# Cross-attention plus gated FFN: eleven fp32r-split down products in batch 1 instead of seven, three split buffers, four more clips on ScalarE

## Chip, cores and metric

One core of one Trainium2 chip. The metric is the device time of the kernel in microseconds (us), the median of its runs. Engines are called PE (TensorE), DVE (VectorE), ACT (ScalarE), POOL (GpSimd) and SP (SyncE, which issues most DMAs).

## The reference, cut to what matters

A cross-attention block and then a top-4-of-16 mixture of gated experts, for 2 batches of 512 tokens of width 128. Only the second half is touched by the change:

```python
logits = xn @ wg + bg                          # 16 experts, top 4, softmax -> gate_full
h = einsum('th,ehd->etd', xn, w1) + b1         # "up": 128 -> 256 for every expert
a = minimum(h[..., ::2], LIMIT)                # even half
b = clip(h[..., 1::2], -LIMIT, LIMIT)          # odd half
s = a * sigmoid(ALPHA * a) * (b + 1.0)
y = einsum('eti,eih->eth', s, w2) + b2         # "down": 128 -> 128 for every expert
t = einsum('eth,te->th', y, gate_full)
return x + t
```

Every expert is computed for all tokens and weighted with its gate, so there are 2 x 16 = 32 expert steps.

## The kernel before, in words

After the attention the kernel runs 32 steps n = 16 b + e (batch b, expert e). All 512 tokens of a batch are the columns of one tile, features are the partitions. Each engine has its own program, written out by hand, with semaphores between them; an engine runs its program strictly in that order. The work of a step n:

- PE `up(n)`: an odd half (into bank 2 or 3, `HB[n % 2]`) and then an even half (into bank 5 or 4, `HA[n % 2]`). Each half is three fp32r products, L1166, L1167 and L1170, because weight and input are split into a high and a low fp32r part. The odd half of n waits until the clip of n-2 has read its bank, the even half until the gelu of n-2 has.
- ACT `activate(n)` (L868): the gelu of the even half, into `ge`.
- The clip of the odd half, into `bt`: on DVE one instruction (`upper`, L651), or, for the n listed in `ON_SCALAR`, on ACT two Relus in a row (L877, L880). Before, batch 1 has 20, 24 and 28 on ACT.
- DVE `gated(n)` (L664 or L668): clip times gate, into `pg`; the gates of all tokens come by DMA in a ring of 8.
- DVE `product(n)` (L678): `sg` = gelu times `pg`. It waits for `ge` and `pg` of n.
- PE `down(n)`, issued after `up(n + 3)`: either one fp32 product (L1218), or, for the n listed in `THREE`, three fp32r products (L1209, L1211, L1214). For these ACT first casts `sg` to fp32r (`high_product`, L896, into `sgh`), and DVE subtracts that from `sg` (`low_product`, L692, into `sgl`); the weights w2 are split once in the same way (`high_down` on ACT, L889; `low_down` on DVE, L684). All downs of a batch add up in one PSUM bank.

The DVE program of a step is `upper(n)`, then `gated(n-1)` if the clip of n-1 was on ACT in batch 1 (`LATE`), `product(n-1)`, `low_product(n-2)` if n-2 is in `THREE`, and `gated(n)` if n is not in `LATE`. The ACT program of a step in batch 1 is the clip (if listed), `activate(n)`, then `high_product(n-1)` if n-1 is in `THREE`. Between steps 17 and 19 ACT also copies the finished sum of batch 0 out of its bank (`sum0`, L970, waits for the last down of batch 0) and makes the residual term of batch 1 in four instructions (`bases(1)`, L825).

At the end DVE makes the last product in two halves (L772), adds the residual to the accumulated bank (L779, after down 30), and adds the last down to it (L783).

Of the kernel before, what the change touches and what calls it, by code (L numbers as in the profile page):

```python
# [36 lines left out]
N = T * P  # L37
D = 128
# [9 lines left out]
E = 16  # L48
I = 128
# [30 lines left out]
NORM_STEPS = ((0, 0, T // 2), (0, T // 2, T), (1, 0, T))  # L80
STEPS = B * E
RING = 8
ON_SCALAR = (0, 2, 3, 4, 6, 7, 10, 11, 20, 24, 28)
ON_VECTOR = tuple(n for n in range(STEPS) if n not in ON_SCALAR)
HALVES = (slice(0, N // 2), slice(N // 2, N))
SHIFTS = (0, 1, 3, 2, 4, 5, 6, 7)
GH, GH2, GL = SQ, 2 * SQ, 3 * SQ
LATE = tuple(n for n in ON_SCALAR if n > E)
THREE = tuple(range(E, STEPS - 3, 2))
Q = 4  # L90
QUADS = E // Q


def build(nc, x, first, later, ctx, rows, b2, w1, w2, b1, out):
    gate_rows = nc.dram_tensor("gate_rows", (E, B, N), FP32).ap()
    st = ExitStack()
    with st:  # L97
        def sb(name, shape, dt=FP32):
            return st.enter_context(nc.sbuf_tensor(name, shape, dt))

        def sem(name):
            return st.enter_context(nc.semaphore(name))
# [13 lines left out]
        w2_sb = sb("w2_sb", [I, E, D])  # L116
# [35 lines left out]
        o_sb = sb("o_sb", [D, B, N])  # L152
        with nc.sbuf_tensor("pr", [P, B, G, N], FP32) as pr:
            pass
        w2h = sb("w2h", [I, E // 2, D], FP32R)
        w2l = sb("w2l", [I, E // 2, D], FP32R)
        sgh = [sb(f"sgh{s}", [I, N], FP32R) for s in range(2)]
        sgl = [sb(f"sgl{s}", [I, N], FP32R) for s in range(2)]
        den = sb("den", [P, N])
        rc = sb("rc", [P, NB, HG])  # L160
        rs = sb("rs", [D, N])
# [35 lines left out]
        NS = 4  # L197
# [3 lines left out]
        sg = [sb(f"sg{s}", [I, N]) for s in range(NS)]  # L201
# [22 lines left out]
        ACC = bank[0:2]  # L224
# [10 lines left out]
        w2_in = [sem(f"w2_in{q}") for q in range(QUADS)]  # L235
# [35 lines left out]
        w2h_made = sem("w2h_made"); w2l_made = sem("w2l_made"); sgh_made = sem("sgh_made"); sgl_made = sem("sgl_made")  # L271
# [3 lines left out]
        down_done = sem("down_done"); sum0_made = sem("sum0_made")  # L275
# [187 lines left out]
        def _(dve):  # L463
# [190 lines left out]
            def gated(n):  # L654
# [16 lines left out]
            def product(n):  # L671


                dve.wait_ge(ge_made, n + 1)
                dve.wait_ge(pg_made, n + 1)
                if n >= NS:
                    dve.wait_ge(down_done, n - NS + 1)
                nc.vector.scalar_tensor_tensor(sg[n % NS][:], ge[n % NS][:], GELU_AT_LIMIT, pg[n % 2][:],  # L678
                                               ALU.min, ALU.mult).then_inc(sg_made, 1)

            def low_down(h):
                dve.wait_ge(w2h_made, h + 1)
                at = slice(h * Q, (h + 1) * Q)
                nc.vector.tensor_tensor(w2l[:, at], w2_even[:, at], w2h[:, at].bitcast(FP32), ALU.subtract  # L684
                                        ).then_inc(w2l_made, 1)

            def low_product(n):
                i = THREE.index(n)
                dve.wait_ge(sgh_made, i + 1)
                if i >= 2:  # L690
                    dve.wait_ge(down_done, THREE[i - 2] + 1)
                nc.vector.tensor_tensor(sgl[i % 2][:], sg[n % NS][:], sgh[i % 2][:].bitcast(FP32),  # L692
                                        ALU.subtract).then_inc(sgl_made, 1)

            def step(n):
                if n in ON_VECTOR:
                    upper(n)
                if n - 1 in LATE:
                    gated(n - 1)
                product(n - 1)  # L700
                if n - 2 in THREE:
                    low_product(n - 2)
                if n not in LATE:
                    gated(n)
# [47 lines left out]
            step(4)  # L752
            step(5)
            low_down(0)
            step(6)
            low_part(2)
# [5 lines left out]
            find(1)  # L762
            step(10)
            weigh(1)
            for n in range(11, STEPS):
                step(n)

            dve.wait_ge(ge_made, STEPS)
            dve.wait_ge(pg_made, STEPS)
            dve.wait_ge(down_done, STEPS - NS)  # L770
# [17 lines left out]
        def _(act):  # L788
# [14 lines left out]
            def query(i):  # L803
                b, cols, _, qw = QUERY_STEPS[i]
                act.wait_ge(q_psum, i + 1)
                nc.scalar.activation(qT[:, b, cols], qw[:, cols], ACT.Identity, bias=par("bq")).then_inc(q_made, 1)

            def keep_x1(i):
                _, lo, hi = NORM_STEPS[i]
                act.wait_ge(stats2_made, hi)  # L810
                nc.scalar.copy(x1[:, 0, lo:hi], WO[0][i][:, lo * P:hi * P].rearrange("p (t c) -> p t c", c=D)
                               ).then_inc(x1_kept, 1)
# [58 lines left out]
            def upper(n):  # L871

                i = ON_SCALAR.index(n)
                act.wait_ge(hb_psum, n + 1)
                if n >= NS:
                    act.wait_ge(pg_made, n - NS + 1)
                nc.scalar.activation(bt[n % NS][:], HB[n % 2][:], ACT.Relu, bias=lmb[:, n % E:n % E + 1],  # L877
                                     scale=-1.0).then_inc(below_made, 1)
                act.wait_ge(below_made, i + 1)
                nc.scalar.activation(bt[n % NS][:], bt[n % NS][:], ACT.Relu, bias=two_l[:], scale=-1.0  # L880
                                     ).then_inc(above_made, 1)

            def high_down(h):
                act.wait_ge(ov_psum, B)
                act.wait_ge(den_psum, 3)
                act.wait_ge(w2_in[2 * h], 16)
                act.wait_ge(w2_in[2 * h + 1], 16)
                at = slice(h * Q, (h + 1) * Q)
                nc.scalar.copy(w2h[:, at], w2_even[:, at]).then_inc(w2h_made, 1)  # L889

            def high_product(n):
                i = THREE.index(n)
                act.wait_ge(sg_made, n + 1)
                if i >= 2:
                    act.wait_ge(down_done, THREE[i - 2] + 1)
                nc.scalar.copy(sgh[i % 2][:], sg[n % NS][:]).then_inc(sgh_made, 1)  # L896

            def step(n):
                if n in ON_SCALAR and n > E:
                    upper(n)  # L900
                activate(n)
                if n in ON_SCALAR and n < E:
                    upper(n)
                if n - 1 in THREE:
                    high_product(n - 1)
# [50 lines left out]
            high_part(2)  # L956
            step(7)
            step(8)
            for n in range(9, 13):
                step(n)  # L960
            bases(0)
            step(13)
# [19 lines left out]
        def _(pe):  # L982
# [218 lines left out]
            def down(n, last=False):  # L1201
                b, e = divmod(n, E)
                if b == 0 and e % Q == 0:
                    pe.wait_ge(w2_in[e // Q], 16)
                if n in THREE:
                    i = THREE.index(n)
                    pe.wait_ge(w2l_made, e // (2 * Q) + 1)
                    pe.wait_ge(sgh_made, i + 1)
                    nc.tensor.matmul(ACC[b][:], w2h[:, e // 2], sgh[i % 2][:], start=False, stop=False,  # L1209
                                     skip_group_check=True)  # L1210
                    nc.tensor.matmul(ACC[b][:], w2l[:, e // 2], sgh[i % 2][:], start=False, stop=False,  # L1211
                                     skip_group_check=True)
                    pe.wait_ge(sgl_made, i + 1)
                    nc.tensor.matmul(ACC[b][:], w2h[:, e // 2], sgl[i % 2][:], start=False, stop=False,  # L1214
                                     skip_group_check=True).then_inc(down_done, 1)
                    return
                pe.wait_ge(sg_made, n + 1)
                nc.tensor.matmul(ACC[b][:], w2_sb[:, e], sg[n % NS][:], start=False, stop=last,  # L1218
                                 skip_group_check=True).then_inc(down_done, 1)
# [6 lines left out]
                             stop=True).then_inc(kv_psum, 1)  # L1226
# [90 lines left out]
                down(n, last=n == STEPS - 2)  # L1317
            for i, cols in enumerate(HALVES):
                pe.wait_ge(bt_made, len(ON_VECTOR))
                pe.wait_ge(sg_made, STEPS + i)  # L1320
                nc.tensor.matmul(LAST[i][:, cols], w2_sb[:, E - 1], sg[(STEPS - 1) % NS][:, cols], start=True,
                                 stop=True).then_inc(down_done, 1)
# [45 lines left out]
```

## Time and profile before

| | |
|---|---|
| median of 3 runs | 110.63 us (110.31 to 110.73) |
| the profiled execution | 110.05 us, of which the traced span is 107.5 us |
| granted TensorE clock, mean over the span | 0.997 of 2.4 GHz |
| busy shares of the span | PE 94%, DVE 90%, ACT 62%, POOL 40% |

The time of an execution holds some 2.5 us around the span of its trace. Busy shares are averages over the whole kernel; the change lies in the last 45 us, so the rows below are read by stage.

### The profile page before, as it was taken

To read this page: it belongs to the slowest core of one execution; us is meant where nothing else is said; L and a number is where in the kernel's file an instruction comes from. 1 tells how busy PE (TensorE), PEld (TensorE's weight loads), DVE (VectorE), ACT (ScalarE), POOL (GpSimd) and SP (SyncE) were. 2 spreads that over 40 slices of the span, in tenths; PEclk is the share of its full clock that TensorE was granted. 3 is DMA by queue.
4 is the path that set the end of the run, shared out by engine and by line. 5 is a ranking of instruction groups with operands and counts; after the bars stand their busy time and mean duration, and the time that the engine had idled before them with its cause. 6 is when DMAs were issued, how large, how long until landed. Compare 5 with 4: busy or idle time off the path is not lost. (4 is left out here: it accounts for less than half of the span.)

```text
span 107.5 us, 1581 instructions
## 1 busy us (share of the span) xinstructions
PE 101.1 (94%) x434; PEld 65.9 (61%) x434; DVE 96.6 (90%) x227; ACT 66.8 (62%) x124; POOL 42.5 (40%) x62
## 2 busy tenths in 40 slices
PE   5999999889998999999999999999999999999990
PEld 2363455538483866677666666767687776876630
DVE  1798998997899999999999999999899979989991
ACT  3243587797979586994489634248963884486200
POOL 2375999795089998994460000005000000000000
PEclk9999999999999999999999999999999999999998
DMA  2989991000002877414200007997327420000002
GB/s 83 298 205 261 309 358 47 3 0 0 0 0 60 287 267 299 158 43 118 55 6 3 0 12 229 250 281 241 115 78 228 145 98 0 0 0 0 0 0 98
DMA packets 8759, 12.46 MB, mean 116 GB/s; under 512 B 1120, under 2 KB 4240, under 8 KB 8752
## 3 DMA queue, kind: packets, MB, share of 16 engines
q1 hardware_dynamic: 8464, 12.08, 36.5%
q10 hardware_dynamic: 288, 0.30, 0.8%
q8 instruction: 3, 0.05, 0.2%
q14 instruction: 4, 0.03, 0.1%
HBM read 11.79 MB, written 0.59 MB: 115 GB/s over the span
## 5 line engine op out<-in xcount | busy, mean ns | idle before, releaser
L868 ACT ACTIVATE ge<-bank,b_sb 128x512 f32<-128x512 f32 x32 | 21.7, 683 | 16.2 <-PE bank L1170 16.1
L1166 PE MATMUL bank<-xh,w1h 128*128 128x512 f32 x64 | 31.6, 494 | 0.0
L1170 PE MATMUL bank<-xlo,w1h 128*128 128x512 f32 x64 | 25.3, 395 | 0.0
L1167 PE MATMUL bank<-xh,w1l 128*128 128x512 f32 x64 | 25.2, 394 | 0.0
L1218 PE MATMUL bank<-sg,w_sb 128*128 128x512 f32 x48 | 24.7, 598 | 0.3 <-DVE sg L678 0.2
L678 DVE SCALAR_TENSOR_TENSOR sg<-ge,pg 128x512 f32<-128x512 f32 x31 | 22.5, 727 | 0.8
L651 DVE TENSOR_SCALAR bt<-bank,b1p 128x512 f32<-128x512 f32 x21 | 15.6, 744 | 1.5 <-PE bank L1170 1.5
L1166 PEld LDWEIGHTS bank<-xh,w1h 128*128 128x128 f32 x64 | 12.1, 188 | 6.7 <-issue 4.0
L1167 PEld LDWEIGHTS bank<-xh,w1l 128*128 128x128 f32 x64 | 12.1, 189 | 5.1 <-issue 3.4
L378 POOL TENSOR_TENSOR w1l<-w_sb,w1h 128x256 fp32r<-128x256 f32 x16 | 14.4, 928 | 0.2
L1170 PEld LDWEIGHTS bank<-xlo,w1h 128*128 128x128 f32 x64 | 12.0, 188 | 2.9
L668 DVE SCALAR_TENSOR_TENSOR pg<-bt,gates 128x512 f32<-128x512 f32 x20 | 13.6, 682 | 0.0
L1218 PEld LDWEIGHTS bank<-sg,w_sb 128*128 128x128 f32 x48 | 8.8, 189 | 3.8 <-DVE sg L678 1.4
L459 POOL TENSOR_TENSOR o_sb<-sum,baseT 128x512 f32<-128x512 f32 x1 | 1.5, 1488 | 18.2 <-ACT sum L970 18.2
L877 ACT ACTIVATE bt<-bank,lmb 128x512 f32<-128x512 f32 x11 | 7.5, 682 | 1.5 <-PE bank L1170 1.5
L880 ACT ACTIVATE bt<-bt,two_l 128x512 f32<-128x512 f32 x11 | 8.0, 723 | 0.4
L359 POOL TENSOR_TENSOR mxd<-mx,pk 128x512 fp32r<-128x512 f32 x7 | 7.6, 1112 | 0.1
L664 DVE SCALAR_TENSOR_TENSOR pg<-bt,gates 128x512 f32<-128x512 f32 x9 | 7.2, 802 | 0.0
L986 PE MATMUL bank<-warm 128*128 128x512 bf16 x15 | 5.7, 511 | 1.2 <-DVE warm L706 1.2
L896 ACT CAST sgh<-sg 128x512 fp32r<-128x512 f32 x7 | 4.3, 620 | 3.5 <-DVE sg L678 3.4
L817 ACT ACTIVATE pr<-bank 128x512 f32<-128x512 f32 x8 | 4.3, 596 | 2.6 <-PE bank L1031 2.6
L848 ACT CAST w1h<-w_sb 128x256 fp32r<-128x256 f32 x16 | 5.6, 426 | 0.0
(136 smaller groups left out, 148.1 us busy)
## 6 DMA issues: line engine op xcount, KB each, us to landing
gates<-gate_rows SPq DMA_DIRECT2D x29, 256.0 KB, 3.8
w_sb<-in_w SPq DMA_DIRECT2D x4, 512.0 KB, 6.9
w_sb<-in_w SPq DMA_DIRECT2D x4, 256.0 KB, 7.2
x_sb<-in_x SPq DMA_DIRECT2D x1, 256.0 KB, 3.5
out<-o_sb SPq DMA_DIRECT2D x1, 256.0 KB, 3.5
out<-o_sb SPq DMA_DIRECT2D x2, 128.0 KB, 1.8
cx<-in_ctx ACTq DMA_DIRECT2D x1, 160.0 KB, 3.1
pk<-in_first SPq DMA_DIRECT2D x1, 148.5 KB, 2.9
```

The lines of the kernel that those rows point to most:

```text
L359: nc.gpsimd.tensor_tensor(mxd[:, g].rearrange("p (n t) -> p n t", t=SQ), mx[:, b, g].unsqueeze(2).to_broadcast([P, NB, SQ]), par("token_ma ...
L378: nc.gpsimd.tensor_tensor(w1_of(w1l, e), w1_of(w1_sb, e), w1_of(w1h, e).bitcast(FP32), ALU.subtract).then_inc(w1l_made, 1)
L651: nc.vector.tensor_scalar(bt[n % NS][:], HB[n % 2][:], b1p[:, n % E:n % E + 1], LIMIT + 1.0, ALU.add, ALU.min).then_inc(bt_made, 1)
L668: nc.vector.scalar_tensor_tensor(pg[n % 2][:], bt[n % NS][:], 1.0 - LIMIT, weights[:], ALU.max, ALU.mult).then_inc(pg_made, 1)
L678: nc.vector.scalar_tensor_tensor(sg[n % NS][:], ge[n % NS][:], GELU_AT_LIMIT, pg[n % 2][:], ALU.min, ALU.mult).then_inc(sg_made, 1)
L868: nc.scalar.activation(ge[n % NS][:], HA[n % 2][:], ACT.Gelu_apprx_sigmoid, bias=b1_sb[:, n % E:n % E + 1]).then_inc(ge_made, 1)
L877: nc.scalar.activation(bt[n % NS][:], HB[n % 2][:], ACT.Relu, bias=lmb[:, n % E:n % E + 1], scale=-1.0).then_inc(below_made, 1)
L880: nc.scalar.activation(bt[n % NS][:], bt[n % NS][:], ACT.Relu, bias=two_l[:], scale=-1.0).then_inc(above_made, 1)
L1166: nc.tensor.matmul(dst[:], high, xh[:, b], start=True, stop=False)
L1167: nc.tensor.matmul(dst[:], low, xh[:, b], start=False, stop=False)
L1170: nc.tensor.matmul(dst[:], high, xlo[:, b], start=False, stop=True).then_inc(done, 1)
L1218: nc.tensor.matmul(ACC[b][:], w2_sb[:, e], sg[n % NS][:], start=False, stop=last, skip_group_check=True).then_inc(down_done, 1)
```

## The change

`THREE` goes from the seven even steps 16 to 28 to eleven steps: 17, 21, 25 and 29 are added. Their w2 are split by one more `high_down` on ACT (between steps 10 and 11) and one more `low_down` on DVE (between steps 13 and 14). `sgh` and `sgl` get three buffers each instead of two. `ON_SCALAR` gets 18, 22, 26 and 31, so four more clips of batch 1 run as two Relus on ACT, and their `gated` on DVE moves behind the next step's `upper`.

```diff
-ON_SCALAR = (0, 2, 3, 4, 6, 7, 10, 11, 20, 24, 28)
+ON_SCALAR = (0, 2, 3, 4, 6, 7, 10, 11, 18, 20, 22, 24, 26, 28, 31)
...
-THREE = tuple(range(E, STEPS - 3, 2))
+THREE = (16, 17, 18, 20, 21, 22, 24, 25, 26, 28, 29)
+SPLIT = 3
...
-        sgh = [sb(f"sgh{s}", [I, N], FP32R) for s in range(2)]
-        sgl = [sb(f"sgl{s}", [I, N], FP32R) for s in range(2)]
+        sgh = [sb(f"sgh{s}", [I, N], FP32R) for s in range(SPLIT)]
+        sgl = [sb(f"sgl{s}", [I, N], FP32R) for s in range(SPLIT)]
...
             def low_product(n):
                 i = THREE.index(n)
                 dve.wait_ge(sgh_made, i + 1)
-                if i >= 2:
-                    dve.wait_ge(down_done, THREE[i - 2] + 1)
+                if i >= SPLIT:
+                    dve.wait_ge(down_done, THREE[i - SPLIT] + 1)
...
-            for n in range(11, STEPS):
+            for n in range(11, 14):
                 step(n)
-
+            low_down(2)
+            for n in range(14, STEPS):
+                step(n)
+
+            gated(STEPS - 1)
             dve.wait_ge(ge_made, STEPS)
...
-            for n in range(9, 13):
+            for n in range(9, 11):
+                step(n)
+            high_down(2)
+            for n in range(11, 13):
                 step(n)
...
             for i, cols in enumerate(HALVES):
                 pe.wait_ge(bt_made, len(ON_VECTOR))
+                pe.wait_ge(below_made, len(ON_SCALAR))
                 pe.wait_ge(sg_made, STEPS + i)
```

On ACT, at the change of batches (`sum0` is the copy of batch 0's sum; buffer numbers are n mod 4, so ge2 and ge3 are steps 18 and 19, bt0 and ge0 step 20), the program before is:

```order
L970 COPY sum0<-bank0 128x512
L868 ACTIVATE ge2<-bank5,b1_sb 128x512
L825 ACTIVATE base<-x1,nmr,r1p 128x128 x4
L868 ACTIVATE ge3<-bank4,b1_sb 128x512
L896 CAST sgh1<-sg2 128x512
L877 ACTIVATE bt0<-bank2,lmb 128x512
L880 ACTIVATE bt0<-bt0,two_l 128x512
L868 ACTIVATE ge0<-bank5,b1_sb 128x512
```

and in the changed kernel, at the same place:

```order
L985 COPY sum0<-bank0 128x512
L889 ACTIVATE bt2<-bank2,lmb 128x512
L892 ACTIVATE bt2<-bt2,two_l 128x512
L880 ACTIVATE ge2<-bank5,b1_sb 128x512
L908 CAST sgh1<-sg1 128x512
L837 ACTIVATE base<-x1,nmr,r1p 128x128 x4
L880 ACTIVATE ge3<-bank4,b1_sb 128x512
L908 CAST sgh2<-sg2 128x512
L889 ACTIVATE bt0<-bank2,lmb 128x512
L892 ACTIVATE bt0<-bt0,two_l 128x512
L880 ACTIVATE ge0<-bank5,b1_sb 128x512
```

Between the copy of the sum and the gelu of step 19 (ge3) stand three more instructions: the two Relus of clip 18 and the cast of step 17.

On DVE, from the product of step 18 (sg2) to that of step 20 (sg0), before:

```order
L678 SCALAR_TENSOR_TENSOR sg2<-ge2,pg0 128x512
L668 SCALAR_TENSOR_TENSOR pg1<-bt3,gates3 128x512
L678 SCALAR_TENSOR_TENSOR sg3<-ge3,pg1 128x512
L692 TENSOR_TENSOR sgl1<-sg2,sgh1 128x512
L651 TENSOR_SCALAR bt1<-bank3,b1p 128x512
L664 SCALAR_TENSOR_TENSOR pg0<-bt0,gates4 128x512
L678 SCALAR_TENSOR_TENSOR sg0<-ge0,pg0 128x512
```

and in the changed kernel, from the same product of step 18 on:

```order
L686 SCALAR_TENSOR_TENSOR sg2<-ge2,pg0 128x512
L700 TENSOR_TENSOR sgl1<-sg1,sgh1 128x512
L676 SCALAR_TENSOR_TENSOR pg1<-bt3,gates3 128x512
L686 SCALAR_TENSOR_TENSOR sg3<-ge3,pg1 128x512
L700 TENSOR_TENSOR sgl2<-sg2,sgh2 128x512
L659 TENSOR_SCALAR bt1<-bank3,b1p 128x512
L672 SCALAR_TENSOR_TENSOR pg0<-bt0,gates4 128x512
L686 SCALAR_TENSOR_TENSOR sg0<-ge0,pg0 128x512
```

The low product of step 17 (sgl1 from sg1) is new here; from the product of step 19 (sg3) to that of step 20 the order is the same as before.

Further on, DVE before, from the product of step 24 (sg0) to that of step 27 (sg3):

```order
L678 SCALAR_TENSOR_TENSOR sg0<-ge0,pg0 128x512
L668 SCALAR_TENSOR_TENSOR pg1<-bt1,gates1 128x512
L651 TENSOR_SCALAR bt2<-bank2,b1p 128x512
L678 SCALAR_TENSOR_TENSOR sg1<-ge1,pg1 128x512
L692 TENSOR_TENSOR sgl0<-sg0,sgh0 128x512
L668 SCALAR_TENSOR_TENSOR pg0<-bt2,gates2 128x512
L651 TENSOR_SCALAR bt3<-bank3,b1p 128x512
L678 SCALAR_TENSOR_TENSOR sg2<-ge2,pg0 128x512
L668 SCALAR_TENSOR_TENSOR pg1<-bt3,gates3 128x512
L678 SCALAR_TENSOR_TENSOR sg3<-ge3,pg1 128x512
```

and in the changed kernel:

```order
L686 SCALAR_TENSOR_TENSOR sg0<-ge0,pg0 128x512
L676 SCALAR_TENSOR_TENSOR pg1<-bt1,gates1 128x512
L686 SCALAR_TENSOR_TENSOR sg1<-ge1,pg1 128x512
L700 TENSOR_TENSOR sgl0<-sg0,sgh0 128x512
L659 TENSOR_SCALAR bt3<-bank3,b1p 128x512
L672 SCALAR_TENSOR_TENSOR pg0<-bt2,gates2 128x512
L686 SCALAR_TENSOR_TENSOR sg2<-ge2,pg0 128x512
L700 TENSOR_TENSOR sgl1<-sg1,sgh1 128x512
L676 SCALAR_TENSOR_TENSOR pg1<-bt3,gates3 128x512
L686 SCALAR_TENSOR_TENSOR sg3<-ge3,pg1 128x512
```

A clip (`upper`, bt2) has gone and a low product (sgl1) has come, and a `gated` now stands directly ahead of the product that reads it three times instead of once.

## Rows read from the trace of the kernel before

**Rows 1.** The page's line of busy time, share of the span and instructions.
```profile
PE 101.1 (94%) x434; PEld 65.9 (61%) x434; DVE 96.6 (90%) x227; ACT 66.8 (62%) x124; POOL 42.5 (40%) x62
```

**Rows 2.** Stretches: length, busy PE, PEld, DVE, ACT, POOL, then granted clock, DMA.
```profile
0.00:10.00 10.00, 8.12 (x36) 3.91 (x36) 6.32 (x33) 3.38 (x6) 4.39 (x15) 1.00 0.76 211
...
86.70:91.00 4.30, 4.30 (x18) 3.15 (x18) 3.73 (x6) 2.87 (x5) 0.00 (x0) 1.00 0.10 35
```

**Rows 3.** PE, timeline: start, duration, instruction, [idle before]; steps 26 to 28.
```profile
87.67 0.39 PE L1209 MATMUL bank<-sgh,w2h 128*128 128x512 f32 x1
...
88.37 0.39 PE L1166 MATMUL bank<-xh,w1h 128*128 128x512 f32 x1
...
89.77 1.02 PE L1218 MATMUL bank<-sg,w_sb 128*128 128x512 f32 x2
...
90.86 0.39 PE L1167 MATMUL bank<-xh,w1l 128*128 128x512 f32 x1
```

**Rows 4.** DVE, timeline, the last stretch without a wait on PE.
```profile
95.86 0.75 DVE L651 TENSOR_SCALAR bt<-bank,b1p 128x512 f32<-128x512 f32 x1 [0.25 <-PE bank L1170]
...
102.24 0.68 DVE L668 SCALAR_TENSOR_TENSOR pg<-bt,gates 128x512 f32<-128x512 f32 x1
103.02 0.76 DVE L772 SCALAR_TENSOR_TENSOR sg<-ge,pg 128x256 f32<-128x256 f32 x2
```

**Rows 5.** The chain that ended last, its longest piece: start, us, what.
```profile
103.78 0.61 DVE sum L779
```

**Rows 6.** ACT, timeline, steps 17 to 20.
```profile
73.02 0.59 ACT L970 COPY sum<-bank 128x512 f32<-128x512 f32 x1 [1.77 <-PE bank L1218]
73.50 0.69 ACT L868 ACTIVATE ge<-bank,b_sb 128x512 f32<-128x512 f32 x1
74.08 1.64 ACT L825 ACTIVATE base<-x,nmr,r1p 128x128 f32<-128x128 f32 x4
75.62 0.68 ACT L868 ACTIVATE ge<-bank,b_sb 128x512 f32<-128x512 f32 x1
76.19 0.61 ACT L896 CAST sgh<-sg 128x512 fp32r<-128x512 f32 x1
76.70 0.69 ACT L877 ACTIVATE bt<-bank,lmb 128x512 f32<-128x512 f32 x1
...
78.05 1.39 ACT L868 ACTIVATE ge<-bank,b_sb 128x512 f32<-128x512 f32 x2
```

**Rows 7.** DVE, timeline, from the product of step 19 to that of step 20.
```profile
76.40 0.69 DVE L678 SCALAR_TENSOR_TENSOR sg<-ge,pg 128x512 f32<-128x512 f32 x1
77.01 0.69 DVE L692 TENSOR_TENSOR sgl<-sg,sgh 128x512 fp32r<-128x512 f32 x1
78.06 0.75 DVE L651 TENSOR_SCALAR bt<-bank,b1p 128x512 f32<-128x512 f32 x1 [0.36 <-PE bank L1170]
78.72 0.68 DVE L664 SCALAR_TENSOR_TENSOR pg<-bt,gates 128x512 f32<-128x512 f32 x1
79.50 0.69 DVE L678 SCALAR_TENSOR_TENSOR sg<-ge,pg 128x512 f32<-128x512 f32 x1
```

**Rows 8.** DVE, timeline, its longest wait on PE after step 20.
```profile
87.17 0.75 DVE L651 TENSOR_SCALAR bt<-bank,b1p 128x512 f32<-128x512 f32 x1 [0.67 <-PE bank L1170]
```

**Rows 9.** ACT, timeline, the gelu behind the place of the new high_down.
```profile
54.86 0.69 ACT L868 ACTIVATE ge<-bank,b_sb 128x512 f32<-128x512 f32 x1 [0.41 <-PE bank L1170]
```

**Rows 10.** Splitting w2, by tile: ns min/median/max, first and last start us.
```profile
L889 ACT CAST w2h<-w_sb x2: 603/610/617, 42.5 to 43.0; 128x512 fp32r<-128x512 f32 x2
L684 DVE TENSOR_TENSOR w2l<-w_sb,w2h x2: 704/966/1227, 43.5 to 47.6; 128x512 fp32r<-128x512 f32 x2
```

**Rows 11.** DVE and PE, timeline: clip of step 14, odd half of step 16.
```profile
63.66 0.74 DVE L651 TENSOR_SCALAR bt<-bank,b1p 128x512 f32<-128x512 f32 x1
...
65.64 0.80 PE L1166 MATMUL bank<-xh,w1h 128*128 128x512 f32 x1
```

**Rows 12.** PE, timeline: even half of step 21.
```profile
77.86 0.39 PE L1166 MATMUL bank<-xh,w1h 128*128 128x512 f32 x1
```

More of the change, by code:

```diff
@@ L154, in build @@
             pass
-        w2h = sb("w2h", [I, E // 2, D], FP32R)
-        w2l = sb("w2l", [I, E // 2, D], FP32R)
-        sgh = [sb(f"sgh{s}", [I, N], FP32R) for s in range(2)]
-        sgl = [sb(f"sgl{s}", [I, N], FP32R) for s in range(2)]
+        w2h = sb("w2h", [I, SPLIT * Q, D], FP32R)
+        w2l = sb("w2l", [I, SPLIT * Q, D], FP32R)
+        sgh = [sb(f"sgh{s}", [I, N], FP32R) for s in range(SPLIT)]
+        sgl = [sb(f"sgl{s}", [I, N], FP32R) for s in range(SPLIT)]
         den = sb("den", [P, N])
@@ L282, in build, with w2_part, w2_at @@
         w2_even = w2_sb[:].rearrange("i (k h) d -> i k h d", h=2)[:, :, 0]
+        w2_second = w2_sb[:].rearrange("i (k q) d -> i k q d", q=Q)[:, :, 1]
+        def w2_part(h):
+            return w2_second if h == SPLIT - 1 else w2_even[:, h * Q:(h + 1) * Q]
+        def w2_at(e):
+            return e // 2 if e % 2 == 0 else 2 * Q + e // Q
         def gates_count(n):
@@ L683, in low_down @@
                 at = slice(h * Q, (h + 1) * Q)
-                nc.vector.tensor_tensor(w2l[:, at], w2_even[:, at], w2h[:, at].bitcast(FP32), ALU.subtract
+                nc.vector.tensor_tensor(w2l[:, at], w2_part(h), w2h[:, at].bitcast(FP32), ALU.subtract
                                         ).then_inc(w2l_made, 1)
@@ L689, in low_product @@
                 dve.wait_ge(sgh_made, i + 1)
-                if i >= 2:
-                    dve.wait_ge(down_done, THREE[i - 2] + 1)
-                nc.vector.tensor_tensor(sgl[i % 2][:], sg[n % NS][:], sgh[i % 2][:].bitcast(FP32),
+                if i >= SPLIT:
+                    dve.wait_ge(down_done, THREE[i - SPLIT] + 1)
+                nc.vector.tensor_tensor(sgl[i % SPLIT][:], sg[n % NS][:], sgh[i % SPLIT][:].bitcast(FP32),
                                         ALU.subtract).then_inc(sgl_made, 1)
@@ L885, in high_down @@
                 act.wait_ge(den_psum, 3)
-                act.wait_ge(w2_in[2 * h], 16)
-                act.wait_ge(w2_in[2 * h + 1], 16)
+                for q in range(QUADS) if h == SPLIT - 1 else (2 * h, 2 * h + 1):
+                    act.wait_ge(w2_in[q], 16)
                 at = slice(h * Q, (h + 1) * Q)
-                nc.scalar.copy(w2h[:, at], w2_even[:, at]).then_inc(w2h_made, 1)
+                nc.scalar.copy(w2h[:, at], w2_part(h)).then_inc(w2h_made, 1)
             def high_product(n):
@@ L893, in high_product @@
                 act.wait_ge(sg_made, n + 1)
-                if i >= 2:
-                    act.wait_ge(down_done, THREE[i - 2] + 1)
-                nc.scalar.copy(sgh[i % 2][:], sg[n % NS][:]).then_inc(sgh_made, 1)
+                if i >= SPLIT:
+                    act.wait_ge(down_done, THREE[i - SPLIT] + 1)
+                nc.scalar.copy(sgh[i % SPLIT][:], sg[n % NS][:]).then_inc(sgh_made, 1)
             def step(n):
@@ L1206, in down @@
                     i = THREE.index(n)
-                    pe.wait_ge(w2l_made, e // (2 * Q) + 1)
+                    pe.wait_ge(w2l_made, w2_at(e) // Q + 1)
                     pe.wait_ge(sgh_made, i + 1)
-                    nc.tensor.matmul(ACC[b][:], w2h[:, e // 2], sgh[i % 2][:], start=False, stop=False,
+                    nc.tensor.matmul(ACC[b][:], w2h[:, w2_at(e)], sgh[i % SPLIT][:], start=False, stop=False,
                                      skip_group_check=True)
-                    nc.tensor.matmul(ACC[b][:], w2l[:, e // 2], sgh[i % 2][:], start=False, stop=False,
+                    nc.tensor.matmul(ACC[b][:], w2l[:, w2_at(e)], sgh[i % SPLIT][:], start=False, stop=False,
                                      skip_group_check=True)
                     pe.wait_ge(sgl_made, i + 1)
-                    nc.tensor.matmul(ACC[b][:], w2h[:, e // 2], sgl[i % 2][:], start=False, stop=False,
+                    nc.tensor.matmul(ACC[b][:], w2h[:, w2_at(e)], sgl[i % SPLIT][:], start=False, stop=False,
                                      skip_group_check=True).then_inc(down_done, 1)
```

## The prediction

> **What bounds the kernel now.** I read the busy line first: PE 94% and DVE 90%, so two engines compete for the bound [rows 1]. The stretches of the span then tell the stages apart: in 86.70 to 91.00 PE is busy for all of its 4.30 us, DVE for 3.73 and ACT for 2.87, all at the full granted clock [rows 2]. So in batch 1 PE sets the pace, DVE has little to spare and ACT much. The timeline of PE gives the price of a down. Three fp32r products run from 87.67 to 88.37, 0.70 us. An fp32 down starts at 89.77 and the second product of the next half at 90.86; less one fp32r product (0.23) that leaves 0.86 [rows 3].
>
> The end is not PE's. DVE takes a clip at 95.86 after a 0.25 us wait on PE, and from there to the last product at 103.02 it runs without a wait on another engine [rows 4]; the chain of waits ends in DVE's last product and the addition behind it [rows 5]. What the kernel ends on is therefore when DVE gets to its tail, and that depends on PE only where DVE still waits for PE: 0.67 us at 87.17 [rows 8] and the 0.25 at 95.86 [rows 4].
>
> **The change part by part, PE.** The seven old steps stay in `THREE`; 17, 21, 25 and 29 come in. Each of the four saves 0.86 - 0.70 = 0.16 us [rows 3], 0.64 in all, and 0.48 (17, 21 and 25) before the odd half of step 29 from which DVE's tail starts.
>
> **The batch 1 prologue.** One more cast of w2 takes 0.61 us on ACT, as the two others did [rows 10]; ACT idled 0.41 us ahead of the gelu behind it [rows 9], and the next cast-like instruction starts 0.51 after one (76.19 to 76.70 [rows 6]). So that gelu is 0.1 us late at most, and nothing waits for it so soon. One more subtraction costs DVE 0.70 to 1.23 us, as the two others did [rows 10]. It falls ahead of clip 14, at 63.66. That clip was done at 64.40, and PE took the bank at 65.64 [rows 11], a lead of 1.24 us that covers either price. DVE is then 0.6 to 1.2 us late for some steps, and the clip of step 18, no longer on DVE, gives back 0.66 of that [rows 7]. Price nothing; without the cover it would be 0.6, the lower end less the overlap with the next instruction.
>
> **The change of batches, ACT.** This is the term that decides. ACT copies batch 0's sum at 73.02, a time set by PE's last down of batch 0, which the change doesn't move. Behind it stood the gelu of step 18 at 73.50, the four residual instructions from 74.08 to 75.62 and the gelu of step 19 at 75.62 [rows 6]. Now clip 18 goes between: two Relus, 76.70 to 78.05 for clip 20, 1.35 us [rows 6]. And behind gelu 18 comes the cast of step 17, 0.51 from start to start [rows 6]. Clip 18 can't go earlier, as it stands behind the copy in ACT's program. So gelu 19 starts at 75.62 + 1.35 + 0.51 = 77.48 and ends 0.68 later, at 78.16.
>
> Who waits for it: DVE's product 19, before at 76.40, right behind that gelu's end at 76.30 [rows 6, 7]. It now starts at 78.26, 1.86 late, with all of DVE behind it. PE waits too: its even half 21 needs that bank, stood at 77.86 [rows 12], would stand at 77.70, and now starts at about 78.3.
>
> From product 19 DVE goes on without waits: low product 18 0.61 later, clip 21 0.61 after that, `gated` 20 0.66 after, product 20 0.78 after (all spacings of [rows 7]): 78.87, 79.48, 80.14, 80.92. ACT is just in time: cast 18 at 78.05, clip 20 from 78.56, done at about 80.0. Product 20 was at 79.50, so the delay is 1.42; the 0.36 us that DVE waited for PE there [rows 7] has been used up.
>
> **From product 20 to the last product, DVE.** Before: 79.50 to 103.02, 23.52 us [rows 4, 7]. After, counted from the two programs: 35 instructions from product 20 to `gated` 31, of which 5 clips at 0.66 and 30 others at 0.60 (before 8 and 27), 3.3 + 18.0 = 21.3. Where a `gated` stands directly ahead of the product that reads it, the product starts 0.78 after it and not 0.60 [rows 4, 7], for its input must be written first. Such pairs are 10 in this stretch, before 5: 1.8. Sum 23.1, if DVE never waits for another engine. So it can win back 0.4 of the 1.42, its former waits on PE less the new gaps, and the last product starts about 1.0 late. Moving four clips off DVE buys nothing here: 4 x 0.66 go, 4 x 0.60 come as low products, and five gaps of 0.18.
>
> **The tail.** The last product at 103.02 goes to 104.0. Down 29 now needs a low product, which stands 1.38 ahead of the last product (0.60 + 0.78), so at 102.6; its result is there at 103.3, the third product of down 29 and the fp32 down 30 (1.02 long [rows 3]) end at about 104.6 to 104.7. The addition behind the last product, 0.67 after its start, would start at 104.67: a tie, for which I add 0.05.
>
> **The sum.** 1.0 + 0.05 = 1.05 us. The profiled execution goes from 110.05 to 111.1. The median of the runs lies 0.58 above that execution, so I forecast 110.63 + 1.05 = 111.7. Bounds: if the five added gaps are hidden (0.9 less), 110.8; if the whole PE saving also counts, 110.2. Upwards, if ACT's casts, which wait for products and now stand behind a clip and a gelu, hold DVE 0.3 us in each of three four-step rounds, 112.6.
>
> **A rule for the change and one against it.** ACT's two Relus take 1.35 us where DVE's clip takes 0.66 [rows 6, 7]. The Trainium skill ("ScalarE: Activation LUTs", section on rules for kernel authors) says to run relu, min and max on VectorE rather than ScalarE, which it calls up to about 3 times slower in bf16. The trace shows 2.05 times in fp32; by the page's factor clip 18 would cost 1.98 and the estimate would be 112.3, but the sum goes by the row. The other way, the Trainium skill ("Perfetto Trace Analysis", section on optimizing Scalar/DVE operations) holds that moving work to ScalarE can make sense when DVE is saturated. By that rule the second rival below comes true; the rows agree that DVE is nearly full and ACT is not, on average, but not just behind the copy of the sum.
>
> **Rivals.**
> 1. Slower still, about 112.3: in each round of four steps ACT is late too, as in the upper bound. For it: each DVE wait now passes on with no slack. Against it: a round adds to ACT one clip (1.35) and one cast (0.51), 1.9 on top of 2.87 in 4.30 us, half a round [rows 2], so 4.6 to 6.6 of about 8.6.
> 2. Faster, about 110.2: the delay at product 19 is won back and PE's saving reaches the end. The point that decides: product 20 may be no more than 23.52 - 23.1 = 0.4 late for DVE to reach its last product in time. From there 0.48 less the tail's own 0.1 counts, and at best the full 0.64, 110.0. For it: PE was the full engine [rows 2]. Against it: gelu 19 would have to come 1.0 us sooner than I work out.
> 3. No change that can be measured, about 110.8: the new gaps are hidden because ACT or PE makes DVE wait at the same places anyway, and part of the 1.42 is won back.
> 4. The change doesn't shorten the downs: excluded, for the same three products stand in the trace seven times at this price.
> 5. The clock: PE will idle about 1 us in short pieces between 75 and 81. In 0 to 10 us PE idled 1.9 us, and the granted clock stayed at 1.00, 2.4 GHz [rows 2]. A drop to 1.2 GHz over one round would add PE's own 8.6 us. The Trainium skill ("TensorE: Matmul & The Clock Gate", section on a second HAM failure mode) tells of a kernel in which frequent short idles between matmul groups made the clock swing; here the rows speak against that.
>
> **How the numbers follow.** Forecast 0.60, rival 1 0.15, rival 3 0.16, rival 2 0.07, rival 5 0.02. Half a per cent (0.55 us) is about what a measurement of this kernel can tell. Rival 2 gives 110.0 to 110.3, astride the bound of faster; a little of rival 3 with noise adds to it. Faster 0.07, same 0.16, slower 0.77. The range goes from 110.5, into rival 3, to 112.6, the upper bound; about 0.15 is left out.
>
> **What would show it.** Right: gelu 19 ends near 78.2 and product 19 starts right behind it; even half 21 waits; DVE has no wait on PE longer than 0.2 us after 82 us, and its last product starts near 104.0; down 29 waits for its low product. Wrong: product 20 before 80 us, or DVE waits on PE as long as before, or the two casts of a round hold DVE. It would be wrong as a whole if DVE's 0.18 us gaps vanish, or if PE ends the kernel.

## The result and the profile after

The changed kernel takes 111.16 us (median of 7 runs, 110.95 to 111.66) against 110.36 (7 runs, 110.05 to 110.73): ratio 1.0085, 95% interval 1.0067 to 1.0103. It is slower, by 0.7 to 1.1 us where 1.05 was forecast, and inside the range.

The trace shows the forecast wait. To compare the two traces I set a common zero: PE's product for the bias of batch 1, which the change does not move, starts at 63.16 before and at 63.88 after. So 0.72 us is taken off the times after. First that product, in the timeline of PE before and then after:

```profile
63.16 0.80 PE L1158 MATMUL bank<-gX,b2x 128*128 128x512 f32 x1
```

```profile
63.88 0.80 PE L1173 MATMUL bank<-gX,b2x 128*128 128x512 f32 x1
```

ACT's timeline after, from the copy of batch 0's sum on (answers to [rows 6]):

```profile
73.73 0.59 ACT L985 COPY sum<-bank 128x512 f32<-128x512 f32 x1 [1.17 <-PE bank L1233]
74.22 0.69 ACT L889 ACTIVATE bt<-bank,lmb 128x512 f32<-128x512 f32 x1
74.94 0.72 ACT L892 ACTIVATE bt<-bt,two_l 128x512 f32<-128x512 f32 x1
75.57 0.68 ACT L880 ACTIVATE ge<-bank,b_sb 128x512 f32<-128x512 f32 x1
76.14 0.61 ACT L908 CAST sgh<-sg 128x512 fp32r<-128x512 f32 x1
76.65 1.65 ACT L837 ACTIVATE base<-x,nmr,r1p 128x128 f32<-128x128 f32 x4
78.21 0.67 ACT L880 ACTIVATE ge<-bank,b_sb 128x512 f32<-128x512 f32 x1
```

The copy starts where it did (73.01 on the old zero), and gelu 19 at 77.49, where 77.48 was worked out. DVE behind it (answers to [rows 7]), from clip 19 to product 20:

```profile
74.43 0.75 DVE L659 TENSOR_SCALAR bt<-bank,b1p 128x512 f32<-128x512 f32 x1 [0.54 <-PE bank L1185]
75.77 0.69 DVE L672 SCALAR_TENSOR_TENSOR pg<-bt,gates 128x512 f32<-128x512 f32 x1 [0.59 <-ACT bt L892]
...
78.91 0.69 DVE L686 SCALAR_TENSOR_TENSOR sg<-ge,pg 128x512 f32<-128x512 f32 x1 [0.47 <-ACT ge L880]
...
80.83 0.69 DVE L672 SCALAR_TENSOR_TENSOR pg<-bt,gates 128x512 f32<-128x512 f32 x1
81.62 0.69 DVE L686 SCALAR_TENSOR_TENSOR sg<-ge,pg 128x512 f32<-128x512 f32 x1
```

DVE now waits for ACT twice, for clip 18 (0.59) and gelu 19 (0.47). Product 20 stands at 80.90 on the old zero against 79.50. From there DVE's rows show no wait on another engine down to the tail (answers to [rows 4, 5, 8]; the second fence is PE's wait for the low product of 29, the third the chain that ended last):

```profile
83.61 0.68 DVE L700 TENSOR_TENSOR sgl<-sg,sgh 128x512 fp32r<-128x512 f32 x1
84.35 0.75 DVE L659 TENSOR_SCALAR bt<-bank,b1p 128x512 f32<-128x512 f32 x1
...
104.15 0.68 DVE L672 SCALAR_TENSOR_TENSOR pg<-bt,gates 128x512 f32<-128x512 f32 x1
104.92 0.76 DVE L784 SCALAR_TENSOR_TENSOR sg<-ge,pg 128x256 f32<-128x256 f32 x2
105.69 0.69 DVE L791 TENSOR_TENSOR sum<-bank,baseT 128x512 f32<-128x512 f32 x1
106.41 0.76 DVE L795 TENSOR_TENSOR o_sb<-bank,sum 128x256 f32<-128x256 f32 x2
```

```profile
104.28 0.50 PE L1229 MATMUL bank<-sgl,w2h 128*128 128x512 f32 x1 [1.04 <-DVE sgl L700]
```

```profile
105.26 0.42 DVE sg L784
...
105.69 0.70 DVE sum L791
...
106.41 0.42 DVE o_sb L795
```

I call the time from the bias product to the end of DVE's last row the last stretch. Before, DVE's last row is this one:

```profile
104.41 0.76 DVE L783 TENSOR_TENSOR o_sb<-bank,sum 128x256 f32<-128x256 f32 x2
```

It ends at 105.17, so the last stretch is 42.01 us; after, it ends at 106.41 + 0.76 = 107.17 and lasts 43.29. That is **1.28 longer**.

The time of an execution is more than its span. In the runs the span grew from 107.7 to 109.4 (medians), 1.7 us, of which the last stretch holds 1.28; the rest lies ahead of it or behind DVE's end (the zero point alone lay between 63.15 and 63.88 in the profiles of this study; the 63.88 is from the changed kernel's profiled execution, which at 111.66 us was the slowest of its seven). Against that, the time outside the span fell from 2.50 to 1.78. The prediction did not have that; three experiments below are on it.

At the change of batches PE idled for 0.17 us (6.60 less 6.43), not for the 1 us that the prediction's fifth rival has. The granted clock was 1.00, which is 2.4 GHz, there and in a later stretch (answers to [rows 2], below). It was also 1.00 from 103 to 104 us, where PE waited for the low product of 29 and was busy for 0.25 of 1.00 us.

```profile
75.60:82.20 6.60, 6.43 (x26) 4.15 (x25) 5.78 (x9) 6.25 (x13) 0.10 (x1) 1.00 0.29 84
86.94:91.12 4.18, 4.18 (x20) 3.38 (x19) 4.00 (x8) 3.16 (x6) 0.00 (x0) 1.00 0.40 116
```

### The profile page after: what moved, and what is told of

Same layout as the page of the kernel before. It is cut to its first block and busy times, and to the rows that moved or that the text cites. A ratio compares the mean times of both kernels' runs of the same rounds, so it can differ in the third digit from the quotient of the medians.

```text
span 109.9 us, 1620 instructions
## 1 busy us (share of the span) xinstructions
PE 102.2 (93%) x438; PEld 67.0 (61%) x438; DVE 97.3 (89%) x228; ACT 73.8 (67%) x137; POOL 42.4 (39%) x62
## 5 line engine op out<-in xcount | busy, mean ns | idle before, releaser
L1181 PE MATMUL bank<-xh,w1h 128*128 128x512 f32 x64 | 30.7, 479 | 0.0
L1233 PE MATMUL bank<-sg,w_sb 128*128 128x512 f32 x40 | 20.6, 596 | 0.3 <-DVE sg L686 0.3
L659 DVE TENSOR_SCALAR bt<-bank,b1p 128x512 f32<-128x512 f32 x17 | 12.7, 745 | 0.6 <-PE bank L1185 0.5
L889 ACT ACTIVATE bt<-bank,lmb 128x512 f32<-128x512 f32 x15 | 10.2, 683 | 1.5 <-PE bank L1185 1.5
L892 ACT ACTIVATE bt<-bt,two_l 128x512 f32<-128x512 f32 x15 | 10.9, 724 | 0.5
L908 ACT CAST sgh<-sg 128x512 fp32r<-128x512 f32 x11 | 6.8, 617 | 5.1 <-DVE sg L686 5.1
L1233 PEld LDWEIGHTS bank<-sg,w_sb 128*128 128x128 f32 x40 | 7.4, 189 | 2.7 <-DVE sg L686 0.6
L700 DVE TENSOR_TENSOR sgl<-sg,sgh 128x512 fp32r<-128x512 f32 x11 | 7.5, 684 | 0.0
```

Of the source, the lines that this page charges most:

```text
L659: nc.vector.tensor_scalar(bt[n % NS][:], HB[n % 2][:], b1p[:, n % E:n % E + 1], LIMIT + 1.0, ALU.add, ALU.min).then_inc(bt_made, 1)
L1181: nc.tensor.matmul(dst[:], high, xh[:, b], start=True, stop=False)
```

## The experiments

All were compared with the kernel before on the same chip. The table gives the total, and from the profile DVE's times from the bias product on (in us, each row's start less that of the bias product in the same trace), and the median time outside the span.

| kernel | median us | ratio to before, interval | product 19 | product 20 | last product | last stretch | outside |
|---|---|---|---|---|---|---|---|
| before | 110.1 to 110.4 | 1 | 13.24 | 16.34 | 39.86 | 42.01 | 2.50 |
| changed | 111.16 | 1.0085 (1.0067 to 1.0103) | 15.03 | 17.74 | 41.04 | 43.29 | 1.78 |
| clips only | 109.81 | 0.9964 (0.9947 to 0.9981) | 14.51 | 17.21 | 39.67 | 41.93 | 2.15 |
| eleven only | 110.73 | 1.0048 (1.0031 to 1.0064) | 14.09 | 16.74 | 40.96 | 43.20 | 1.82 |
| clip 18 on DVE | 110.06 | 0.9980 (0.9966 to 0.9993) | 14.09 | 16.73 | 40.09 | 42.33 | 1.82 |
| copy later | 110.86 | 1.0056 (1.0035 to 1.0077) | 13.98 | 17.73 | 40.93 | 43.16 | 1.81 |
| copy later, no addition | 110.14 | 1.0008 (0.9983 to 1.0033) | 13.99 | 16.63 | 40.09 | 42.33 | 1.80 |
| residual earlier | 110.60 | 1.0033 (1.0016 to 1.0050) | 14.66 | 17.31 | 40.62 | 42.86 | 1.81 |
| without 29 | 110.24 | 1.0005 (0.9991 to 1.0020) | 15.03 | 17.73 | 40.44 | 42.58 | 1.90 |
| other clips | 109.60 | 0.9949 (0.9931 to 0.9968) | 14.10 | 16.74 | 38.95 | 41.13 | 1.79 |
| other clips, longer ACT | 109.46 | 0.9925 (0.9897 to 0.9953) | 14.11 | 16.76 | 38.96 | 41.15 | 1.80 |
| before, 13 copies more | 109.87 | 0.9974 (0.9959 to 0.9988) | 13.24 | 16.33 | 39.85 | 42.01 | 2.17 |
| before, 26 copies more | 109.88 | 0.9974 (0.9954 to 0.9993) | 13.25 | 16.34 | 39.86 | 42.01 | 2.14 |

**The two halves of the change apart.** The clips alone:

```diff
-THREE = (16, 17, 18, 20, 21, 22, 24, 25, 26, 28, 29)
+THREE = (16, 18, 20, 22, 24, 26, 28)
...
-            low_down(2)
...
-            high_down(2)
```

> The four clips on ACT, but only the seven old fp32r downs. Theory A (gelu 19 comes late behind the copy of batch 0's sum, and the changed DVE program, full with low products, has no slack to win it back): gelu 19 is still 1.35 us later than before and product 20 about 0.8 later, but DVE has four clips (2.6 us) less to do, wins it back by waiting less for PE, and the end comes where it was: 0 to -0.1 us against before. Rival B (the late gelu costs by itself, because PE waits for it too): +0.5 to +0.9. Rival C (moving clips to ACT pays, the low products alone cost): -0.3 or better.

Product 20 came 0.87 late (17.21 against 16.34), as far as A said. But the last product came 0.19 early, and the last stretch is 0.08 shorter. DVE in that kernel:

```profile
77.82 0.69 DVE L686 SCALAR_TENSOR_TENSOR sg<-ge,pg 128x512 f32<-128x512 f32 x1 [0.54 <-ACT ge L879]
```

The wait for gelu 19 is there, and yet it costs nothing, since DVE has four clips less to do and wins it back: further on its trace still has three waits on PE, of 0.23 each. Rival B, that a late gelu costs by itself, fell. By the total alone rival C (-0.3 or better) would fit, as it is 0.40 lower; but 0.35 of that lies outside the span, and the last stretch speaks for A.

The eleven downs alone:

```diff
-ON_SCALAR = (0, 2, 3, 4, 6, 7, 10, 11, 18, 20, 22, 24, 26, 28, 31)
+ON_SCALAR = (0, 2, 3, 4, 6, 7, 10, 11, 20, 24, 28)
...
-            gated(STEPS - 1)
```

> The eleven fp32r downs with three buffers, the clips as before (20, 24, 28 on ACT). Gelu 19 is late only by the cast of step 17, 0.5 us. Theory A with DVE's load as its second half: DVE has four low products more (2.4 us) and no clip less, so it runs without waits from product 20 on and ends 0.8 to 1.0 us later than before, although product 20 is nearly in time. Rival B (only the late gelu costs): 0 to +0.2. Rival D (PE's saving decides): -0.3 to -0.6.

Product 20 came only 0.40 late, and the last stretch is 1.19 longer all the same. DVE's four further low products, some 2.4 us at 0.60 each, are more than the waits on PE that they can fill: the three that DVE had before (0.36, 0.67 and 0.25 [rows 4, 7, 8]) are gone from its trace. Rivals B and D fell; A's size for this kernel, 0.8 to 1.0, was 0.2 low. So the cost has two makers, a late start and a DVE program without slack, and the second costs nearly as much as the whole change.

**Clip 18 and the late gelu.** Clip 18 back on DVE:

```diff
-ON_SCALAR = (0, 2, 3, 4, 6, 7, 10, 11, 18, 20, 22, 24, 26, 28, 31)
+ON_SCALAR = (0, 2, 3, 4, 6, 7, 10, 11, 20, 22, 24, 26, 28, 31)
```

> The changed kernel with clip 18 back on DVE, the other three clips on ACT. Theory A: gelu 19 is 1.35 us earlier than in the changed kernel, product 20 about 1.25 earlier, and as DVE runs without waits from there the end is 0.9 to 1.0 earlier: +0.2 to +0.3 us against before. Rival E (the later rounds and the tail make the time, not the change of batches): as the changed kernel, +0.8.

Product 20 moved 1.01 earlier and the last stretch became 0.96 shorter, +0.32 against before, as A had it for the stretch. Rival E fell: one clip at the change of batches makes three quarters of the 1.28. The total is 0.2% below before and not above it, because the time outside the span is 0.68 lower.

The other way to free gelu 19 leaves the clips alone and moves the copy:

```diff
-            for n in range(16, 18):
-                step(n)
-            act.wait_ge(down_done, E)
-            nc.scalar.copy(sum0[:], ACC[0][:]).then_inc(sum0_made, 1)
+            step(16)
+            step(17)
...
+            step(19)
+            act.wait_ge(down_done, E)
+            nc.scalar.copy(sum0[:], ACC[0][:]).then_inc(sum0_made, 1)
```

> The changed kernel with the copy of batch 0's sum moved from ahead of clip 18 to behind the gelu of step 19; all else, DVE's program too, unchanged. Clip 18 no longer stands behind the last down of batch 0 and runs when its bank is ready, about 1.5 us earlier. Theory A: product 20 about 1.1 us earlier than in the changed kernel, the end 0.9 to 1.0 earlier: +0.2 to +0.3 us against before. Rival E (later rounds and tail): +0.8. Rival F (clip 18 itself is too much for ACT, wherever the copy stands): +0.6 to +0.8.

This looked like A's failure: product 19 came 1.05 earlier than in the changed kernel, and product 20 came no earlier at all (17.73 against 17.74). The timeline of DVE and POOL between them gives the reason:

```profile
77.16 0.69 DVE L686 SCALAR_TENSOR_TENSOR sg<-ge,pg 128x512 f32<-128x512 f32 x1
...
77.48 1.53 POOL L467 TENSOR_TENSOR o_sb<-sum,baseT 128x512 f32<-128x512 f32 x1 [22.01 <-ACT sum L988]
...
77.77 1.79 DVE L700 TENSOR_TENSOR sgl<-sg,sgh 128x512 fp32r<-128x512 f32 x1
```

The low product of step 18 took 1.79 us in place of 0.68. The later copy released POOL's addition of batch 0's residual at 77.48, just ahead of it. To test this the addition was left out, and with it batch 0's residual in the output:

```diff
-            nc.scalar.copy(sum0[:], ACC[0][:]).then_inc(sum0_made, 1)
+            nc.scalar.copy(o_sb[:, 0], ACC[0][:]).then_inc(o0_made, 1)
...
-            pool.wait_ge(sum0_made, 1)
-            pool.wait_ge(baseT_made, 1)
-            nc.gpsimd.tensor_tensor(o_sb[:, 0], sum0[:], baseT[:, 0], ALU.add).then_inc(o0_made, 1)
```

> The kernel with the copy of batch 0's sum behind gelu 19, and POOL's addition of batch 0's residual left out (ACT copies the sum straight into the output tile, so batch 0 lacks its residual). In the run with the copy moved alone, product 19 came 1.05 us earlier than in the changed kernel, but the low product of step 18 took 1.79 us in place of 0.68, while POOL ran its addition. Theory G (the two collide, and that took back what the earlier gelu gave): without POOL's addition the low product takes 0.68, product 20 starts 1.0 to 1.1 us earlier than with the addition, and the last stretch ends 0.8 to 1.0 us earlier: total near 110.0. Rival F (clip 18 is too much for ACT, the low product waited for something else): as with the addition, near 110.9.

```profile
77.29 0.69 DVE L683 SCALAR_TENSOR_TENSOR sg<-ge,pg 128x512 f32<-128x512 f32 x1
77.90 0.69 DVE L697 TENSOR_TENSOR sgl<-sg,sgh 128x512 fp32r<-128x512 f32 x1
```

The low product takes 0.69 again, product 20 comes 1.10 earlier than with the addition, and the last stretch is 0.96 shorter than in the changed kernel, the same as with clip 18 on DVE. Theory G held and rival F fell. In the changed kernel the addition runs from 74.40 to 75.70 and lengthens no row of DVE, so leaving it out is not by itself what shortens the stretch. That the place of clip 18 and gelu 19 behind the copy costs 0.96 is now shown twice, by two edits that touch different engines. Both lift two waits together, that of `gated` 18 for clip 18 and that of product 19 for gelu 19.

A third edit lifts only the second of them. It takes the residual instructions out of gelu 19's way:

```diff
+            bases(1)
             for n in range(16, 18):
...
             step(18)
-            bases(1)
```

> The changed kernel with the four residual instructions of batch 1 (1.54 us on ACT) moved from ahead of gelu 19 to ahead of step 16, where ACT idled 1.2 to 1.9 us per step; copy and clips as in the changed kernel. Theory A: gelu 19 now comes right behind clip 18, gelu 18 and cast 17, 1.54 us earlier; product 19 is then held by the DVE work ahead of it and starts about 0.5 earlier than in the changed kernel, as clip 18, which gated 18 waits for, still stands behind the copy. The last stretch 0.4 to 0.6 us shorter than in the changed kernel, total near 110.5, unless POOL's addition hits a low product or a product of DVE. Rival F (only the work of clip 18 counts): as the changed kernel, 110.9 to 111.2.

The last stretch is 0.43 shorter than in the changed kernel, as worked out, and no more, since `gated` 18 still waits 0.59 for clip 18 behind the copy. Product 19 waits for ACT no longer:

```profile
75.13 0.69 DVE L672 SCALAR_TENSOR_TENSOR pg<-bt,gates 128x512 f32<-128x512 f32 x1 [0.59 <-ACT bt L892]
75.92 0.69 DVE L686 SCALAR_TENSOR_TENSOR sg<-ge,pg 128x512 f32<-128x512 f32 x1
...
77.90 0.69 DVE L686 SCALAR_TENSOR_TENSOR sg<-ge,pg 128x512 f32<-128x512 f32 x1
```

So of the 0.96 the late gelu is worth 0.43, and the other 0.53 goes with the late clip 18.

**The tail.** Down 29 as one fp32 product again:

```diff
-THREE = (16, 17, 18, 20, 21, 22, 24, 25, 26, 28, 29)
+THREE = (16, 17, 18, 20, 21, 22, 24, 25, 26, 28)
```

> The changed kernel with down 29 as one fp32 product again (ten fp32r downs). Theory A (DVE runs without slack to the end, so each of its instructions after step 20 counts in full): DVE's last product 0.6 us earlier, and down 30 no longer waits behind the low product of 29: 0.6 to 0.7 us faster than the changed kernel, near 110.5. Rival H (PE's saving on down 29 is worth as much as the low product costs): within 0.2 us of the changed kernel.

Product 20 is where it was (17.73), the last product 0.60 earlier, the last stretch 0.71 shorter. One low product in DVE's tail costs its full 0.60 and 0.11 more behind it, and saves PE 0.16. Rival H fell. The total fell by more than the stretch, from a ratio of 1.0085 to 1.0005, some 0.9 us; what makes the rest is not shown.

**A version from these.** Ten downs without 29, and clips on ACT where nothing is waiting behind them, 23 and 27 in place of 18, 22 and 26:

```diff
-ON_SCALAR = (0, 2, 3, 4, 6, 7, 10, 11, 18, 20, 22, 24, 26, 28, 31)
+ON_SCALAR = (0, 2, 3, 4, 6, 7, 10, 11, 20, 23, 24, 27, 28, 31)
...
-THREE = (16, 17, 18, 20, 21, 22, 24, 25, 26, 28, 29)
+THREE = (16, 17, 18, 20, 21, 22, 24, 25, 26, 28)
```

> Ten fp32r downs (without 29), and the late clips on ACT are 20, 23, 24, 27, 28 and 31 in place of 18, 20, 22, 24, 26, 28 and 31; the copy of the sum stands where it stood. Theory A: gelu 19 is late only by the cast of step 17 (0.5 us), DVE has 0.6 less to do at the end, so the last stretch is 0.6 to 0.9 us shorter than before; total near 109.1. Rival G (POOL's addition hits one of DVE's low products, up to 1.1 us): the last stretch 0 to +0.3 against before, total 109.6 to 110.0. Rival H (the clips' number makes the time): as the ten downs with the old places of clips, near 110.5.

The last stretch is 0.88 shorter than before, as A worked out; the total is 109.60, faster than both kernels. Rivals G and H fell: POOL's addition met product 18 (1.13 us in place of 0.69), as it does in the kernel before, and no low product. Its tail:

```profile
101.46 0.69 DVE L672 SCALAR_TENSOR_TENSOR pg<-bt,gates 128x512 f32<-128x512 f32 x1
102.24 0.76 DVE L784 SCALAR_TENSOR_TENSOR sg<-ge,pg 128x256 f32<-128x256 f32 x2
```

Its bias product starts at 63.29, so the last product stands at 38.95. The total I expected, 109.1, was 0.5 too low. The span did not shrink with the stretch (median 107.8 against 107.7), for SP waits longer for the last output transfer, as its waits show, first of the kernel before and then of this one (total us, times, longest):

```profile
SPq L336 <- DMA out<-o_sb: 1.4, 1, 1.4
```

```profile
SPq L344 <- DMA out<-o_sb: 2.3, 1, 2.3
```

So 0.9 us is given back behind DVE's end. In the changed kernel that wait is 1.4 as before; why it is longer here was not tried.

**The time outside the span.** The kernel before, with idle copies at the end of ACT's program (13, and 26 in the second kernel):

```diff
             for n in range(24, STEPS):
                 step(n)
+            for i in range(13):
+                nc.scalar.copy(pad[:, i:i + 1], two_l[:])
```

> The kernel before with 13 more instructions at the end of ACT's program, each a copy of one column into an unused tile, after ACT's last gelu; they wait for nothing and nothing waits for them. In the runs so far the time of an execution outside its traced span is 2.50 us for the kernel before, 2.15 for the clips alone and 1.8 for the changed kernel and the three with eleven downs, whatever their order. Theory J (it depends on the length of the programs, ACT's among them): outside 1.8 to 2.15, so a total 0.35 to 0.7 us lower than before with the span unchanged. Rival K (it has another cause): outside 2.5, total 110.2.

> The kernel before with 26 idle copies at the end of ACT's program, where 13 took the time outside the span from 2.50 to 2.17. If each further piece of ACT's program takes as much off: outside 1.8, total 0.7 below before. If it is one step that ACT's program passes (129 to 137 instructions all showed the same, and the kernels at 1.8 are those with a longer PE program): outside 2.15 again, total 0.35 below before.

> The ten fp32r downs with the clips 20, 23, 24, 27, 28 and 31 on ACT, and 13 idle copies at the end of ACT's program. If the time outside the span falls in steps that ACT's and PE's programs have both passed here: outside 1.8 as without the copies, total 109.6, no change. If it falls with every 10 instructions or so: outside near 1.5, total 109.2. The last stretch is the same by either.

Thirteen copies that nobody waits for make the kernel before 0.26% faster: the last stretch is 42.01 as before, the median span 107.7 as before, and the time outside 2.17 in place of 2.50. Twenty-six give 2.14, so thirteen more copies take next to nothing more off: it looks like a step and not a slope. On the version above, whose ACT program is already longer, thirteen copies leave the outside time at 1.80 (1.79 without), and the two totals can't be told apart. What is shown is that thirteen idle copies at the end of ACT's program take 0.33 us off the time outside the span. The second step, from 2.15 to 1.8, does not come from the length of ACT's program: the kernel before with thirteen copies and the changed kernel both have 137 instructions there, and show 2.17 and 1.78. It goes with a longer PE program in all runs (434 matmuls in the clips alone, 436 to 438 in the kernels near 1.8), but that was not tried by itself; why either step exists is open.

## Why the prediction was right, and what in it was off

**The price of the downs** held: DVE, not PE, set the end, so the 0.64 us saved on PE never reached it. **The batch 1 prologue** held: the run with the eleven downs alone has both new splits of w2, and its bias product starts at 63.15, before at 63.16. From there to the copy of batch 0's sum it takes 9.85, before 9.86.

**The change of batches** held in its numbers. Gelu 19 was due at 77.48 and came at 77.49; product 20 was due 1.42 late and was 1.40 late (17.74 against 16.34). But the prediction has product 19 wait for gelu 19 alone, and that is one of two waits. `gated` 18 waits first, for clip 18, so product 18 is already 1.24 late (12.67 against 11.43). The sum came out because gelu 19 ends last. What it costs by itself is only 0.43 of the stretch, as the run with the residual earlier shows; moving the clip or the copy, which lifts both waits, takes 0.96 away. The row ahead of product 19 was also misread: before, it starts 0.76 behind `gated` 19 (75.64 to 76.40), the gap of such a pair, and gelu 19, done at 76.30, did not hold it.

PE's even half 21 came at 78.22 on the old zero, where about 78.3 was worked out. Gelu 19 was done just ahead of it, but the row shows no wait: PE was already late, since down 17 had waited for its low product, which stands behind the late product 18. By the rows the two come to the same time:

```profile
77.90 0.50 PE L1229 MATMUL bank<-sgl,w2h 128*128 128x512 f32 x1 [0.17 <-DVE sgl L700]
...
78.94 0.49 PE L1181 MATMUL bank<-xh,w1h 128*128 128x512 f32 x1
```

**From product 20 to the last product** is the term that was mis-sized: 23.1 us were counted, and 23.30 measured (41.04 - 17.74). So DVE won back 0.22 and not 0.4, and the last product came 1.18 late, not 1.0. Part of it is at clip 23, which starts 0.74 after the low product ahead of it (83.61 to 84.35) where 0.60 was counted; PE's last product of its half ends at 84.31:

```profile
83.92 0.39 PE L1185 MATMUL bank<-xlo,w1h 128*128 128x512 f32 x1
```

That DVE has no slack there was the stronger statement: the eleven downs without the clips show that it costs 1.19 with product 20 only 0.40 late.

**The tail** was due to add 0.05; the addition behind the last product starts 0.77 after it and not 0.67 [rows 4], so 0.10.

**The sum** was 1.05, and the last stretch grew by 1.28. The median of the runs grew by 0.80, and by the ratio 0.94, because the sum was carried to the total as if the time outside the span were fixed. That step failed: the time outside the span fell by 0.72, while the rest of the span took back part. Two errors of opposite sign brought the total near the forecast, and that is luck; the range did not need them. The level that was forecast, 111.7, was 0.5 too high: 0.27 of that is the median before, 110.63 over 3 runs and 110.36 over 7.

**The rivals.** ACT late in every round did not come: DVE shows no wait on ACT after 78.91, and ACT itself waits for DVE (1.02 us at 91.15, 1.38 at 99.81). ACT had no less to do than that rival counts: it was busy for 7.18 us from 82.34 to 91.15, a round of four steps. The rival's 6.6 does not follow from its rows, as twice 2.87 and 1.9 more are 7.6. The saving reaching the end did not come. The gaps were not hidden: `gated` 31 to the last product is 0.77 (104.15 to 104.92). The clock stayed at 1.00, with less idle time at the change of batches than that rival supposed.

The rule that ScalarE can relieve a full DVE (the Trainium skill, "Perfetto Trace Analysis", section on optimizing Scalar/DVE operations) did not pay where this change used it: the last stretch is 43.20 with the old clips and 43.29 with four more on ACT. It paid with the clips elsewhere and the low product of 29 left out, 41.13; that low product alone is worth 0.71.

## What to carry to other kernels

Before work goes to an engine that idles on average, look at what stands behind the new place in that engine's program, and at a wait there whose time the change does not move: here a copy that waits for the last product of batch 0. With PE and DVE both nearly full, the saving on PE was worth nothing here, as it put low products on DVE, and one in DVE's tail counted in full. And an edit that moves a release can move a third engine's work onto the bottleneck engine, so look at the duration of the rows, not only at the waits.

## What the runs showed that was not expected

POOL's addition lengthens a DVE instruction with two SBUF inputs that runs beside it. In the run with the copy later, POOL ran from 77.48 to 79.01, and the low product that started at 77.77 ended at 79.56, 1.79 us in place of 0.68; without POOL's addition it took 0.69. The Trainium skill ("SBUF — State Buffer", section on the two separate sides) says that DVE with two SBUF inputs and GpSimd share a port pair that the first holds for its whole instruction while the other blocks; the trace agrees, with DVE ending 0.55 after POOL does.

The kernel before has this collision too, and the prediction did not see it: product 18 takes 1.12 in place of 0.69 and ends 0.54 after POOL does, and `gated` 19 comes late behind it.

```profile
73.68 1.49 POOL L459 TENSOR_TENSOR o_sb<-sum,baseT 128x512 f32<-128x512 f32 x1 [18.22 <-ACT sum L970]
```

```profile
73.93 0.74 DVE L651 TENSOR_SCALAR bt<-bank,b1p 128x512 f32<-128x512 f32 x1
74.59 1.12 DVE L678 SCALAR_TENSOR_TENSOR sg<-ge,pg 128x512 f32<-128x512 f32 x1
75.64 0.68 DVE L668 SCALAR_TENSOR_TENSOR pg<-bt,gates 128x512 f32<-128x512 f32 x1
```

The clip at 73.93, which reads a PSUM bank, is not lengthened. All runs with clip 18 on DVE show product 18 at 1.12 to 1.14. With clip 18 on ACT, POOL's addition falls beside a clip and into DVE's wait, and the collision is gone, unless the copy is moved.

And the time outside the traced span is not the same for all kernels: 2.50 us for the kernel before (2.43 to 2.57 in all runs beside the experiments), 2.17 with 13 idle copies on ACT, 1.78 for the changed kernel.
